# Cross attention: the values of two key tiles multiplied in one run of products

## The chip, the core and the metric

The kernel runs on one core of a Trainium2 chip. The core has TensorE (PE, products; PEld is its load of weights), VectorE (DVE), ScalarE (ACT), GpSimd (POOL) and SyncE (SP, which issues transfers); each works through a queue of its own, and they wait for one another on semaphores. The metric is the device time of one execution in microseconds.

## What is computed

Two decoder layers over x of 8 batches, 256 rows, 512 columns. The part that is changed is the cross attention of the first layer, which treats the 256 rows as channels (16 heads of 16) and the 512 columns as positions:

```
q = Wq·layernorm(x) + bq;  k = Wk·ctx + bk;  v = Wv·ctx + bv
dot = einsum('bhdt,bhds->bhts', q, k) / sqrt(16)
dot = mask * dot - (1 - mask) * 1e6
amap = softmax(dot, axis=-1) * mask
out = einsum('bhts,bhds->bhdt', amap, v);   x = x + out
```

Ahead of it stands a linear recurrence; behind it a mixture of experts, causal self attention, an attention over channels and a second mixture. They are not touched.

## The kernel before

Cross attention is `cross_attend`, 32 groups of four heads (8 batches, 4 groups each). A group has 512 query and 512 key positions a head, cut into four tiles of 128 (`S_TILES`). The scores are computed twice. The first time, for the maxima: 16 **max products** (`scores_for_max`, L893, 128x512, bf16) go to three banks of PSUM, and VectorE reduces each to a column of `neg_max` (`maxima`, L967). When a group's 16 columns are there, TensorE transposes them (`max_transpose`, L878), ScalarE copies the result out of one of the same three banks (`read_max`, L1018), and GpSimd splits it in three bf16 rows that are placed under the queries. These maxima are made three groups ahead (`AHEAD`). The second time the maxima are subtracted in the product itself: for each key tile t and each pair of heads `scores` (L910) makes two products into one half of `s2_ps`, and ScalarE takes the exponential of both at once (L1026, 128x1024) into a slot of `probs`.

Then the **values**: for each key tile t, four products (L902), one a head, each with 32 columns of weights (16 of the head's values and 16 ones, which give the sums), at four column strips of the array, all over 128 key positions, f32. They add up over the four key tiles in `out_ps`. An f32 product has two passes and leaves two records, so a run of values shows as 8 records in the trace. After the fourth tile ScalarE copies `out_ps` to `total` (`read_out`, L1012). Once a batch VectorE inverts the sums (`inverse`, L972 and L974), and GpSimd divides and adds the residual.

The order is written out by hand in `batch` on TensorE. A group is four steps, t = 0 to 3, and each is: a score pair (heads 0 and 1), in step 1 the transposition, a max product, a score pair (heads 2 and 3), a max product, the values of the key tile before (step 0: tile 3 of the group before), two max products. The waits that matter:

- a max product waits until the bank that it writes has been read: the max product three places back, or, for the seventh of a group, the transposed maxima (the transposition takes the fifth place among 17 that go round the three banks);
- a score pair waits for the exponential that read its half of `s2_ps`, two exponentials back;
- values of tile t wait for both exponentials of that tile, and tile 0 also for `read_out` of the group before;
- an exponential waits for its score pair, and for the values that read the slot of `probs` it overwrites, of which there are four: two key tiles.

In the last three groups there are no more maxima to make, so a step is two score pairs and the values.

Of the kernel before, what the change touches and what calls it, by code (L numbers as in the profile page):

```python
# [19 lines left out]
ACT = mybir.ActivationFunctionType  # L20
# [6 lines left out]
P = 128  # L27
B, T, D = 8, 256, 512
# [409 lines left out]
GROUP = 4  # L438
GROUPS = HEADS // GROUP
S_TILES = D // P  # L440
# [270 lines left out]
def cross_attend(nc, x_in, mask_den, q_parts, k_parts, q_mask, k_mask, v_aug, inverses, ident_dram, x_out):  # L711

    AHEAD = 3
    SLOTS = 2 * GROUPS
# [7 lines left out]
    with Stage(nc, "xatt") as st:  # L722
# [7 lines left out]
        m_res = st.sb("m_res", [TILES, P])  # L730
        m_full = st.sb("m_full", [TILES, P])
        m_part = [st.sb(f"m_part{s}", [TILES, PARTS, P], BF16) for s in range(2)]
        probs = st.sb("probs", [P, 4, 2, D])
        total = [st.sb(f"total{s}", [P, GROUPS, D]) for s in range(2)]
        den = st.sb("den", [P, GROUP * GROUPS * D // P])
        inv = st.sb("inv", [P, GROUPS, D])
# [46 lines left out]
        with nc.Block() as block:  # L783
# [79 lines left out]
            @block.tensor  # L863
            def _(pe):
                pe.sem_inc(mT_full, 2)
                pe.sem_inc(out_full, 2)
                pe.wait_ge(loaded, 16)

                def stacks(b, s, slot):

                    turn = 1 + slot // SLOTS
                    pe.wait_ge(stacks_in[slot % SLOTS], 8 * LOADS_A_STEP * (b - s) + 16 * LOADS_A_STEP * turn)

                def max_transpose(m, g):

                    pe.wait_ge(max_done, 2 + TILES * m + 2)
                    bank = s1_bank(g, MAX_AT)
                    nc.tensor.transpose(s1_ps[0:TILES, bank, 0:P], neg_max[(g + 1) % 2][:], ident[:]).then_inc(mT_full, 1)  # L878

                def scores_for_max(m, g, slot, j):  # L880
                    job = j if j < MAX_AT else j + 1
                    if not isinstance(m, int) or m > 0 or j >= S1:
                        if job >= S1:
                            freed = j - S1 + 1 if job > MAX_AT + S1 or job < MAX_AT else j - S1 + 2
                        else:
                            freed = ((-1, 0, -2) if g == 0 else (-2, -1, 0))[job]
                        if job == MAX_AT + S1:
                            if not isinstance(m, int) or m > 0:
                                pe.wait_ge(mT_read, m)
                        else:  # L890
                            pe.wait_ge(max_done, 2 + TILES * m + freed)
                    h, t = j // S_TILES, j % S_TILES
                    nc.tensor.matmul(s1_ps[:, s1_bank(g, job)], q[slot][0:MAX_ROW, h, t * P:(t + 1) * P],  # L893
                                     k[slot][0:MAX_ROW, h, :], start=True, stop=True).then_inc(s1_full, 1)

                def values(n, slot, t):
                    pe.wait_ge(exp_done, 2 + UNITS * n + 2 * t + 2)
                    if t == 0:
                        pe.wait_ge(out_read, n + 1)
                    for h in range(GROUP):  # L900
                        at = slice(32 * h, 32 * h + 32)
                        mm = nc.tensor.matmul(out_ps[at, :], v[slot][:, t, at], probs[:, 2 * (t % 2) + h // 2, h % 2],  # L902
                                              start=(t == 0), stop=(t == S_TILES - 1), tile_position=(0, 32 * h))
                    mm.then_inc(out_full, 1)

                def scores(n, slot, t, pair):
                    pe.wait_ge(exp_done, UNITS * n + 2 * t + pair + 1)
                    for r in range(2):
                        h = 2 * pair + r
                        mm = nc.tensor.matmul(s2_ps[:, pair, r], k[slot][0:DEPTH, h, t * P:(t + 1) * P],  # L910
                                              q[slot][:, h, :], start=True, stop=True)
                    mm.then_inc(s2_full, 1)

                def batch(b, s, first):
                    known = isinstance(b, int)
                    for g in range(GROUPS):
                        n = GROUPS * b + g
                        slot = GROUPS * s + g
                        m, mg, m_slot = n + AHEAD, (g + AHEAD) % GROUPS, (slot + AHEAD) % SLOTS
                        ahead = not known or m < N_GROUPS  # L920
                        if ahead:
                            stacks(b, s, slot + AHEAD)
                        pe.wait_ge(m_loaded, 16 * PARTS * (n + 1))
                        for t in range(S_TILES):
                            scores(n, slot, t, 0)
                            if t == 1 and (ahead or m == N_GROUPS):
                                if ahead:
                                    max_transpose(m, mg)
                                else:
                                    last_transpose()  # L930
                            if ahead:
                                scores_for_max(m, mg, m_slot, 4 * t)
                            scores(n, slot, t, 1)
                            if ahead:
                                scores_for_max(m, mg, m_slot, 4 * t + 1)
                            if t > 0:
                                values(n, slot, t - 1)
                            elif not first or g > 0:
                                values(n - 1, (slot - 1) % SLOTS, S_TILES - 1)
                            if ahead:  # L940
                                scores_for_max(m, mg, m_slot, 4 * t + 2)
                                scores_for_max(m, mg, m_slot, 4 * t + 3)

                def last_transpose():
                    pe.wait_ge(max_done, 2 + TILES * N_GROUPS)
                    nc.tensor.transpose(s1_ps[0:TILES, s1_bank(0, MAX_AT), 0:P], neg_max[1][:], ident[:]).then_inc(mT_full, 1)

                for m in range(AHEAD):
                    stacks(0, 0, m)
                    for j in range(TILES):  # L950
                        if m > 0 and j == MAX_AT:
                            max_transpose(m, m)
                        scores_for_max(m, m, m, j)
                by_batch(pe, batch, 3)
                values(N_GROUPS - 1, SLOTS - 1, S_TILES - 1)

            @block.vector
            def _(dve):
# [41 lines left out]
            @block.scalar  # L1000
            def _(act):
                rows = P // (GROUP * GROUPS)
                for n in range(GROUP * GROUPS):
                    act.dma_start(m_den[n * rows:(n + 1) * rows], mask_den).then_inc(m_den_loaded, 16)
                act.sem_inc(exp_done, 2)
                act.sem_inc(out_read, 1)

                def read_out(b, s, g):
                    act.wait_ge(out_full, 2 + S_TILES * (GROUPS * b + g + 1))
                    if g == 0:  # L1010
                        act.wait_ge(x_done, b + 1)
                    nc.scalar.activation(total[s][:, g], out_ps[:], ACT.Copy).then_inc(out_read, 1)  # L1012

                def read_max(m, g):

                    act.wait_ge(mT_full, 2 + m + 1)
                    act.wait_ge(mT_split, m)
                    nc.scalar.activation(m_full[:], s1_ps[0:TILES, s1_bank(g, MAX_AT), 0:P], ACT.Copy).then_inc(mT_read, 1)  # L1018

                def batch(b, s, first):  # L1020
                    for g in range(GROUPS):
                        n = GROUPS * b + g
                        for u in range(UNITS):
                            act.wait_ge(out_full, S_TILES * n + u // 2 + 1)
                            act.wait_ge(s2_full, UNITS * n + u + 1)
                            nc.scalar.activation(probs[:, u % 4], s2_ps[:, u % 2], ACT.Exp).then_inc(exp_done, 1)  # L1026
                            if u == 2 and (not isinstance(b, int) or n + AHEAD <= N_GROUPS):
                                read_max(n + AHEAD - 1, (g + AHEAD) % GROUPS)
                            if u == 1:
                                if g > 0:  # L1030
                                    read_out(b, s, g - 1)
                                elif not first:
                                    read_out(b - 1, 1 - s, GROUPS - 1)

                for m in range(AHEAD - 1):
                    read_max(m, m + 1)
                by_batch(act, batch, 3)
                read_out(B - 1, 1, GROUPS - 1)

# [1344 lines left out]
```

## Time and profile before

| | us |
|---|---|
| median of 3 runs | 2037.8 (2036.83 to 2038.59) |
| the profiled execution | 2034.35 |
| its span, first to last instruction | 2032.7 |
| cross attention in it, about | 342 to 713 |

The rows further down are of the profiled execution. A row of the timeline gives the start, the time from the first record's start to the last one's end, the engine, the line, the operation, the tiles and how many like instructions in a row it stands for; in brackets the idle time before it and what ended that. Products overlap: the next one starts while the one before still runs out, so what a product holds TensorE for is read from start to start.

### The profile page before, as it was taken

What the parts mean: (1) busy time and instruction counts of PE and PEld (TensorE: products, weight loads), DVE (VectorE), ACT (ScalarE), POOL (GpSimd) and SP (SyncE); (2) the same over time, 40 slices, a digit from 0 to 9 for tenths busy, and PEclk for the clock granted to TensorE, in tenths of its full rate; (3) what the DMA queues carried; (4) which work ended last, traced back from release to release, by engine and by line L of the source; (5) the groups of instructions that cost most, each with busy time, mean ns of one, the idle gap of its engine ahead of it and who ended that gap; (6) DMA issues with size and microseconds to landing.
All of it is one profiled execution on the core that took longest, in us unless ns stands there. A gap on an engine that the chain in (4) does not pass through costs nothing. (4 is left out here: it accounts for less than half of the span.)

```text
span 2032.7 us, 37977 instructions
## 1 busy us (share of the span) xinstructions
PE 1774.1 (87%) x13228; PEld 1106.6 (54%) x13228; DVE 974.9 (48%) x1877; ACT 650.8 (32%) x1181; POOL 501.3 (25%) x622
## 2 busy tenths in 40 slices
PE   6994857999999915999949999987979999999987
PEld 5882421222222214788847677653434448888876
DVE  4566967888888444122224455545654211111111
ACT  3561431777777811422211111101211102222211
POOL 1001334244444311322221212200010112333342
PEclk9996985999999956999979999988989999999999
DMA  3014879587885266344321111104242027485662
GB/s 127 13 40 171 265 244 172 111 129 125 140 136 83 44 191 235 131 149 155 99 84 33 41 36 46 36 12 161 93 138 106 21 73 213 109 241 148 151 134 37
DMA packets 137205, 237.35 MB, mean 117 GB/s; under 512 B 24240, under 2 KB 70248, under 8 KB 136480
## 3 DMA queue, kind: packets, MB, share of 16 engines
q1 hardware_dynamic: 93520, 149.30, 28.9%
q0 software_dynamic: 24208, 61.59, 12.2%
q10 hardware_dynamic: 19392, 25.43, 3.5%
q8 instruction: 41, 0.67, 0.1%
q14 instruction: 44, 0.36, 0.1%
HBM read 166.04 MB, written 69.57 MB: 116 GB/s over the span
## 5 line engine op out<-in xcount | busy, mean ns | idle before, releaser
L1928 PEld LDWEIGHTS moe_gu_ps<-moe_xsT,moe_wgu 128*128 128x128 f32 (+1 forms) x3104 | 359.0, 188 | 44.4 <-issue 43.3
L1928 PE MATMUL moe_gu_ps<-moe_xsT,moe_wgu 128*128 128x128 f32 (+1 forms) x3104 | 362.1, 276 | 5.1 <-issue 4.5
L967 DVE TENSOR_REDUCE xatt_neg_max<-xatt_s_ps 128x1 f32<-128x512 f32 x512 | 318.6, 684 | 70.9 <-PE xatt_s_ps L893 70.6
L1026 ACT ACTIVATE xatt_probs<-xatt_s_ps 128x1024 f32<-128x1024 f32 x256 | 251.0, 1020 | 93.8 <-PE xatt_s_ps L910 93.7
L893 PE MATMUL xatt_s_ps<-xatt_k,xatt_q 102*128 102x512 bf16 x512 | 186.3, 406 | 33.9 <-DMA xatt_v<-v_aug 29.9
L2171 DVE TENSOR_TENSOR moe_act_t<-moe_gate,moe_gu_ps 128x128 f32<-128x128 f32 (+1 forms) x194 | 55.5, 287 | 275.8 <-ACT moe_gate L2002 275.8
L1936 PE MATMUL moe_y_ps<-moe_wd,moe_act_t 128*128 128x512 f32 (+1 forms) x388 | 181.4, 598 | 6.1 <-DVE moe_act_t L2171 6.1
L2002 ACT ACTIVATE moe_gate<-moe_gu_ps 128x128 f32<-128x128 f32 (+1 forms) x194 | 53.7, 277 | 388.9 <-PE moe_gu_ps L1928 388.8
L910 PE MATMUL xatt_s_ps<-xatt_q,xatt_k 105*128 105x512 bf16 x512 | 152.8, 381 | 0.8 <-ACT xatt_probs L1026 0.2
L893 PEld LDWEIGHTS xatt_s_ps<-xatt_k,xatt_q 102*128 102x128 bf16 x512 | 40.8, 98 | 196.4 <-DVE xatt_neg_max L967 115.5
L2176 DVE TENSOR_SCALAR moe_y<-moe_y_ps,moe_slot_weight 128x512 f32 x77 | 57.8, 751 | 186.7 <-PE moe_y_ps L1936 164.1
L902 PE MATMUL xatt_out_ps<-xatt_probs,xatt_v 128*32 128x512 f32 x1024 | 136.4, 604 | 0.7 <-ACT xatt_probs L1026 0.7
L2220 POOL DMA_INDIRECT moe_ring<-moe_xn,moe_slot_token x92 | 89.6, 974 | 105.7 <-DVE moe_slot_row L2186 33.3
L1936 PEld LDWEIGHTS moe_y_ps<-moe_wd,moe_act_t 128*128 128x128 f32 (+1 forms) x388 | 68.4, 192 | 63.5 <-issue 38.9
L2236 POOL DMA_INDIRECT out<-moe_y,moe_slot_row x32 | 50.7, 1585 | 176.6 <-DVE moe_y L2176 95.5
L1878 PE MATMUL moe_gu_ps<-moe_ring,moe_wgu 128*128 128x512 f32 (+1 forms) x192 | 86.1, 609 | 1.2 <-ACTq L1976 1.2
L910 PEld LDWEIGHTS xatt_s_ps<-xatt_q,xatt_k 105*128 105x128 bf16 x512 | 48.5, 98 | 64.1 <-ACT xatt_probs L1026 13.6
L1836 PE MATMUL moe_y_ps<-moe_ident,moe_ring 128*128 128x128 f32 x128 | 24.3, 352 | 53.6 <-DMA moe_rw<-in_moe_router 39.7
L1510 PE MATMUL cattn_s_ps<-cattn_xn,cattn_src 128*128 128x512 f32 x128 | 57.9, 607 | 13.0 <-DMA cattn_src<-in_ctx 13.0
L1991 ACT ACTIVATE moe_xs<-moe_ring 128x512 f32 (+1 forms) x81 | 50.3, 621 | 45.1 <-POOLq L2225 33.9
L1214 PE MATMUL sattn_q_ps<-sattn_xT,attn_wq 128*128 128x128 f32 x512 | 63.7, 285 | 0.9 <-ACT sattn_xT L1287 0.9
L293 PE MATMUL lru_gates_ps<-lru_xT,lru_wi 128*128 (+1 forms) x256 | 62.1, 386 | 1.7 <-ACTq L318 1.7
(252 smaller groups left out, 2464.2 us busy)
## 6 DMA issues: line engine op xcount, KB each, us to landing
moe_wd<-in_moe_w_down SPq DMA_DIRECT2D x24, 512.0 KB, 7.4
moe_wgu<-in_moe_w_gate SPq DMA_DIRECT2D x16, 704.0 KB, 5.0
moe_wgu<-in_moe_w_up SPq DMA_DIRECT2D x16, 704.0 KB, 7.5
y_rows<-moe_y POOLq DMA_DIRECT2D x37, 256.0 KB, 2.3
v_aug<-xproj_v_out POOLq DMA_DIRECT2D x8, 1024.0 KB, 5.9
xatt_v<-v_aug SPq DMA_DIRECT2D x32, 256.0 KB
moe_xn<-moe_ring ACTq DMA_DIRECT2D x8, 1024.0 KB, 9.9
k_parts<-xproj_part ACTq DMA_DIRECT2D x16, 384.0 KB, 6.7
```

The costliest lines, as they stand in the source:

```text
L293: mm = nc.tensor.matmul(gates_ps[:, e, g], w[:, c, e * P:(e + 1) * P], xT[:, c, bass.ds(i * STEP, STEP)], start=(c == 0), stop=(c == DC - 1))
L893: nc.tensor.matmul(s1_ps[:, s1_bank(g, job)], q[slot][0:MAX_ROW, h, t * P:(t + 1) * P], k[slot][0:MAX_ROW, h, :], start=True, stop=True).t ...
L902: mm = nc.tensor.matmul(out_ps[at, :], v[slot][:, t, at], probs[:, 2 * (t % 2) + h // 2, h % 2], start=(t == 0), stop=(t == S_TILES - 1), ...
L910: mm = nc.tensor.matmul(s2_ps[:, pair, r], k[slot][0:DEPTH, h, t * P:(t + 1) * P], q[slot][:, h, :], start=True, stop=True)
L967: nc.vector.tensor_reduce(neg_max[g % 2][:, j:j + 1], s1_ps[:, bank], AX.X, ALU.max, negate=True).then_inc(max_done, 1)
L1026: nc.scalar.activation(probs[:, u % 4], s2_ps[:, u % 2], ACT.Exp).then_inc(exp_done, 1)
L1214: mm = nc.tensor.matmul(out[:, m * P:(m + 1) * P], w[:, c, m * P:(m + 1) * P], xT[s][:, c], start=(c == 0), stop=(c == DC - 1))
L1510: mm = nc.tensor.matmul(s_ps[:, e], src[s][:, c, e * P:(e + 1) * P], xn[s][:, c], start=(c == 0), stop=(c == CC - 1))
L1878: mm = nc.tensor.matmul(gu_ps[0:size, 2 * (m % 2) + g], sgu[:, g, c, at:at + size], xT[:, c, b * BLK:(b + 1) * BLK], start=(c == 0), stop= ...
L1928: mm = nc.tensor.matmul(gu_ps[0:size, m, g * P:(g + 1) * P], wgu[s][:, g, c, at:at + size], xsT[:, c], start=(c == 0), stop=(c == DC - 1))
L1936: mm = nc.tensor.matmul(y_ps[:, 0], act_t[0:size, m], wd[s][0:size, m], start=(m == 0), stop=(m == FT - 1))
L2220: pool.indirect_dma_start(ring[:, at:at + D], None, xn_rows[:, :], bass.IndirectOffsetOnAxis(ap=slot_token[:, n:n + 1], axis=0)).then_inc( ...
```

## The change

`values` multiplies two key tiles, t and t + 1, one behind the other: eight products in place of four, after the exponentials of both. It is called in two steps of a group in place of four: in step 2 for tiles 0 and 1, in step 0 for tiles 2 and 3 of the group before. `probs` grows from four slots to eight, one for each exponential of a group, so an exponential now overwrites what the group before left, and waits for the values of that.

```diff
-        probs = st.sb("probs", [P, 4, 2, D])
+        probs = st.sb("probs", [P, UNITS, 2, D])
...
                 def values(n, slot, t):
-                    pe.wait_ge(exp_done, 2 + UNITS * n + 2 * t + 2)
+                    pe.wait_ge(exp_done, 2 + UNITS * n + 2 * t + 4)
                     if t == 0:
                         pe.wait_ge(out_read, n + 1)
-                    for h in range(GROUP):
-                        at = slice(32 * h, 32 * h + 32)
-                        mm = nc.tensor.matmul(out_ps[at, :], v[slot][:, t, at], probs[:, 2 * (t % 2) + h // 2, h % 2],
-                                              start=(t == 0), stop=(t == S_TILES - 1), tile_position=(0, 32 * h))
-                    mm.then_inc(out_full, 1)
+                    for tt in (t, t + 1):
+                        for h in range(GROUP):
+                            at = slice(32 * h, 32 * h + 32)
+                            mm = nc.tensor.matmul(out_ps[at, :], v[slot][:, tt, at], probs[:, 2 * tt + h // 2, h % 2],
+                                                  start=(tt == 0), stop=(tt == S_TILES - 1), tile_position=(0, 32 * h))
+                        mm.then_inc(out_full, 1)
...
-                            if t > 0:
-                                values(n, slot, t - 1)
-                            elif not first or g > 0:
-                                values(n - 1, (slot - 1) % SLOTS, S_TILES - 1)
+                            if t == 2:
+                                values(n, slot, 0)
+                            elif t == 0 and (not first or g > 0):
+                                values(n - 1, (slot - 1) % SLOTS, 2)
...
-                values(N_GROUPS - 1, SLOTS - 1, S_TILES - 1)
+                values(N_GROUPS - 1, SLOTS - 1, 2)
...
-                            act.wait_ge(out_full, S_TILES * n + u // 2 + 1)
+                            if not isinstance(n, int) or n > 0:
+
+                                act.wait_ge(out_full, 2 + S_TILES * (n - 1) + u // 2 + 1)
                             act.wait_ge(s2_full, UNITS * n + u + 1)
-                            nc.scalar.activation(probs[:, u % 4], s2_ps[:, u % 2], ACT.Exp).then_inc(exp_done, 1)
+                            nc.scalar.activation(probs[:, u], s2_ps[:, u % 2], ACT.Exp).then_inc(exp_done, 1)
```

On TensorE in the loop, from one run of values on, the program before has these rows (L902 are values, L893 max products, L910 score products):

```order
L902 MATMUL xatt_out_ps<-xatt_probs,xatt_v 32x512 x4
L893 MATMUL xatt_s_ps<-xatt_k,xatt_q 128x512 x2
L910 MATMUL xatt_s_ps<-xatt_q,xatt_k 128x512 x2
L893 MATMUL xatt_s_ps<-xatt_k,xatt_q 128x512
L910 MATMUL xatt_s_ps<-xatt_q,xatt_k 128x512 x2
L893 MATMUL xatt_s_ps<-xatt_k,xatt_q 128x512
L902 MATMUL xatt_out_ps<-xatt_probs,xatt_v 32x512 x4
```

The changed program has these on TensorE at the same place (values are now L904, score products L912):

```order
L904 MATMUL xatt_out_ps<-xatt_probs,xatt_v 32x512 x8
L893 MATMUL xatt_s_ps<-xatt_k,xatt_q 128x512 x2
L912 MATMUL xatt_s_ps<-xatt_q,xatt_k 128x512 x2
L893 MATMUL xatt_s_ps<-xatt_k,xatt_q 128x512
L912 MATMUL xatt_s_ps<-xatt_q,xatt_k 128x512 x2
L893 MATMUL xatt_s_ps<-xatt_k,xatt_q 128x512 x3
L912 MATMUL xatt_s_ps<-xatt_q,xatt_k 128x512 x2
L893 MATMUL xatt_s_ps<-xatt_k,xatt_q 128x512
L912 MATMUL xatt_s_ps<-xatt_q,xatt_k 128x512 x2
L893 MATMUL xatt_s_ps<-xatt_k,xatt_q 128x512
L904 MATMUL xatt_out_ps<-xatt_probs,xatt_v 32x512 x8
```

Between two runs of values there stood four max products and two score pairs; now eight and four. Nothing else changes place.

In the last three groups the program before has on TensorE:

```order
L910 MATMUL xatt_s_ps<-xatt_q,xatt_k 128x512 x4
L902 MATMUL xatt_out_ps<-xatt_probs,xatt_v 32x512 x4
L910 MATMUL xatt_s_ps<-xatt_q,xatt_k 128x512 x4
L902 MATMUL xatt_out_ps<-xatt_probs,xatt_v 32x512 x4
L910 MATMUL xatt_s_ps<-xatt_q,xatt_k 128x512 x4
```

And the changed one there, on TensorE:

```order
L904 MATMUL xatt_out_ps<-xatt_probs,xatt_v 32x512 x8
L912 MATMUL xatt_s_ps<-xatt_q,xatt_k 128x512 x8
L904 MATMUL xatt_out_ps<-xatt_probs,xatt_v 32x512 x8
L912 MATMUL xatt_s_ps<-xatt_q,xatt_k 128x512 x8
L904 MATMUL xatt_out_ps<-xatt_probs,xatt_v 32x512 x8
```

Four score pairs stand there between two runs of values in place of two.

## Rows read from the trace of the kernel before

**Rows 1.** The page, busy time, share of the span and instructions, each engine.

```profile
PE 1774.1 (87%) x13228; PEld 1106.6 (54%) x13228; DVE 974.9 (48%) x1877; ACT 650.8 (32%) x1181; POOL 501.3 (25%) x622
```

**Rows 2.** Busy time by stretch: stretch, length, engines, granted clock, DMA share, GB/s.

```profile
400.00:500.00 100.00, 99.02 (x552) 29.55 (x550) 86.48 (x142) 72.20 (x86) 41.20 (x60) 1.00 0.76 125
```

**Rows 3.** Waits from 343 to 712 us: us in total, times, longest.

```profile
ACT xatt_probs L1026 <- PE xatt_s_ps L910: 93.7, 117, 1.2
DVE xatt_neg_max L967 <- PE xatt_s_ps L893: 47.3, 111, 0.6
```

**Rows 4.** Timeline of TensorE, one step of the loop: start, us, instructions.

```profile
398.65 0.60 PE L893 MATMUL xatt_s_ps<-xatt_k,xatt_q 102*128 102x512 bf16 x2
399.09 0.60 PE L910 MATMUL xatt_s_ps<-xatt_q,xatt_k 105*128 105x512 bf16 x2
399.53 0.38 PE L893 MATMUL xatt_s_ps<-xatt_k,xatt_q 102*128 102x512 bf16 x1
399.75 0.60 PE L910 MATMUL xatt_s_ps<-xatt_q,xatt_k 105*128 105x512 bf16 x2
400.18 0.38 PE L893 MATMUL xatt_s_ps<-xatt_k,xatt_q 102*128 102x512 bf16 x1
400.49 1.06 PE L902 MATMUL xatt_out_ps<-xatt_probs,xatt_v 128*32 128x512 f32 x8
401.49 0.60 PE L893 MATMUL xatt_s_ps<-xatt_k,xatt_q 102*128 102x512 bf16 x2
```

**Rows 5.** Timeline, that run's weight loads and its second passes (cut at 401.2).

```profile
400.49 0.16 PEld L902 LDWEIGHTS xatt_out_ps<-xatt_probs,xatt_v 128*32 128x32 f32 x8 [0.43 <-issue]
...
400.94 0.61 PE L902 MATMUL xatt_out_ps<-xatt_probs,xatt_v 128*32 128x512 f32 x4
```

**Rows 6.** Timeline of TensorE, f32 products of another stage, two cuts of one stream.

```profile
1390.57 5.74 PE L1510 MATMUL cattn_s_ps<-cattn_xn,cattn_src 128*128 128x512 f32 x13
...
1390.57 12.18 PE L1510 MATMUL cattn_s_ps<-cattn_xn,cattn_src 128*128 128x512 f32 x28
```

**Rows 7.** Timeline, reductions, the inverse, and a max product that waited.

```profile
399.08 2.48 DVE L967 TENSOR_REDUCE xatt_neg_max<-xatt_s_ps 128x1 f32<-128x512 f32 x4 [0.35 <-PE xatt_s_ps L893]
...
401.92 1.29 DVE L967 TENSOR_REDUCE xatt_neg_max<-xatt_s_ps 128x1 f32<-128x512 f32 x2 [0.35 <-PE xatt_s_ps L893]
...
402.66 0.10 PEld L893 LDWEIGHTS xatt_s_ps<-xatt_k,xatt_q 102*128 102x128 bf16 x1 [0.63 <-DVE xatt_neg_max L967]
...
403.12 0.54 DVE L972 RECIPROCAL xatt_den<-xatt_den 128x64 f32<-128x64 f32 x1
...
403.81 0.22 DVE L974 TENSOR_TENSOR xatt_den<-xatt_den,xatt_m_den 128x64 f32<-128x64 f32 x1
```

**Rows 8.** Timeline of TensorE and ScalarE, behind a run, the step with the transposition.

```profile
392.67 0.60 PE L893 MATMUL xatt_s_ps<-xatt_k,xatt_q 102*128 102x512 bf16 x2
...
393.11 0.60 PE L910 MATMUL xatt_s_ps<-xatt_q,xatt_k 105*128 105x512 bf16 x2
...
393.55 0.27 PE L878 MATMUL xatt_s_ps<-xatt_ident,xatt_neg_max 128*16 128x128 f32 x1
393.75 1.02 ACT L1026 ACTIVATE xatt_probs<-xatt_s_ps 128x1024 f32<-128x1024 f32 x1 [0.34 <-PE xatt_s_ps L910]
...
393.85 0.39 PE L893 MATMUL xatt_s_ps<-xatt_k,xatt_q 102*128 102x512 bf16 x1
...
394.67 0.25 ACT L1018 ACTIVATE xatt_m_full<-xatt_s_ps 16x128 f32<-16x128 f32 x1
```

**Rows 9.** Timeline of TensorE, two transpositions, 27 groups apart.

```profile
358.58 0.27 PE L878 MATMUL xatt_s_ps<-xatt_ident,xatt_neg_max 128*16 128x128 f32 x1
...
676.11 0.27 PE L878 MATMUL xatt_s_ps<-xatt_ident,xatt_neg_max 128*16 128x128 f32 x1
```

**Rows 10.** Timeline of TensorE in the last three groups, one group apart.

```profile
693.10 1.33 PE L910 MATMUL xatt_s_ps<-xatt_q,xatt_k 105*128 105x512 bf16 x4
...
701.62 0.39 PE L910 MATMUL xatt_s_ps<-xatt_q,xatt_k 105*128 105x512 bf16 x1
```

## The prediction, made before the changed kernel was run

> **What bounds the kernel now.** Only cross attention (342 to 713 us of the span) is touched, so its views were read first. In the page's first line TensorE is busy most of the span, ScalarE a third [rows 1]. The stretch view shows who sets the pace there: of 100 us in the loop it is busy 99.02, at the full granted clock, VectorE 86.48 and ScalarE 72.20 [rows 2]. The waits of the stage agree: ScalarE and VectorE wait for TensorE's products, 93.7 and 47.3 us in total [rows 3]. So the loop runs at TensorE's pace. But VectorE is only 14% below it and shares three banks with it, which matters below.
>
> The timeline gives one step of TensorE [rows 4]: two max products 0.44 us, a pair of score products 0.44, a max product 0.22, a score pair 0.43, a max product and the way into the run of values 0.31, the run 1.00. That is 401.49 − 398.65 = 2.84 us. The run's second passes start 0.45 after its first (400.94 against 400.49) [rows 5], and 0.55 later comes the next max product.
>
> **What joining removes.** A plain bf16 product holds TensorE 0.22 us; the last one ahead of a run holds it 0.31, so the way in costs 0.09. A run of its own then costs 0.09 + 0.45 + 0.55 = 1.09, and two cost 2.18. In a joined run the four products of the first key tile are followed by four on the same column strips. What stands between them, the seam, is in no row. Bounds: a stream of f32 products of 512 columns with new weights each time advances 0.43 us a pass ((12.18 − 5.74) / 15 products) [rows 6]; at the other end the seam is a whole way out and in, 0.55 + 0.09 = 0.64. I take 0.43, the row it is nearest to, because the four loads of the second passes already lie under the first ones: all eight loads of a run are done within 0.16 us of its start [rows 5]. A joined run is then 0.45 + 0.43 + 0.43 + 0.55 = 1.86, with the way in 1.95, and saves 0.23. There are 64 of them (32 groups, two each): **−14.7 us, if TensorE never waits.**
>
> The Trainium skill's page "TensorE: Matmul & The Clock Gate", Part 3, "The mechanism", says that weight loads overlap products in flight only when their row groups differ; here all use the same 128 rows. By that rule the second tile's loads would stand bare at the seam, near 0.64, and the sum would be rival B's. The eight loads of [rows 5], under products on the same rows, speak against it.
>
> **What joining adds: waits.** No semaphore waits for anything later than before: the joined run asks for the exponentials that the score pair ahead of it asked for. The eight slots of probabilities end a dependence that cost nothing. What is new is that TensorE gives VectorE and ScalarE nothing for 1.86 us instead of 1.00, twice a group, and then must do eight max products in the 3.6 us between. Let R be the start of the first max product behind a joined run.
>
> *Half 1, key tiles 2 to 0 of the next group.* The reduction of a max product starts 0.43 us after it (398.65, 399.08), the next ones follow at 0.60, each takes 0.68, and TensorE restarts 0.05 after one ends (401.92 + 0.69 = 402.61, 402.66) [rows 7]. VectorE is dry at R: a half's eight reductions, 0.60 apart from R + 0.43, end at R + 0.43 + 7 × 0.60 + 0.68 = R + 5.31, half a microsecond ahead of the next R as it comes out below. So the third reduction behind R starts at R + 0.43 + 1.20 = R + 1.63 and ends at R + 2.31; its bank is wanted by the sixth max product. TensorE would be there at R + 0.44 + 0.44 + 0.22 + 0.43 + 0.22 + 0.22 = R + 1.97, but goes at R + 2.36: a wait of 0.38 us. Behind it: 0.22 + 0.44 + 0.22 + 0.43 + 0.31 = 1.62 to the next run, 1.86 for it. Half 1 lasts 2.36 + 1.62 + 1.86 = 5.84 us; before, two steps of 2.84 make 5.68. **+0.16.**
>
> *Half 2, with the transposition.* The order of work of [rows 8] stays, only without a run in its second step. From R: max products 0.44, scores 0.44, the transposition 0.30, then 0.22, 0.44 and 0.22, so TensorE reaches the seventh max product of the group at R + 2.06. That one takes the bank of the transposed maxima, freed by ScalarE's copy, which stands behind an exponential: exponential at R + 1.08 (393.75 − 392.67), copy 0.92 later, 0.25 long, plus 0.05: R + 2.30. A wait of 0.24, which the run of values covered before. To the next run 0.44 + 0.44 + 0.22 + 0.43 + 0.31 = 1.84, the run 1.86: 6.00. Before: 2.84 + 2.84 + 0.30 = 5.98. **+0.02.** ScalarE's copy of the finished outputs, now later, is hidden: it starts when the run ends, 0.60 long, a good microsecond before the next scores are ready.
>
> A full group goes from 11.66 to 11.84 us. One thing is given back: once a batch VectorE does the inverse of the sums (403.21 to 404.03) [rows 7], which cost TensorE time before; now its 0.82 us fall in the dry time (0.53 ahead of R and 0.43 behind it). From transposition 358.58 to 676.11 [rows 9] lie 27 groups, 317.5 us; after, 27 × 11.84 = 319.7. **+2.2**, and +0.1 for the group on the way out.
>
> *The tail.* The last three groups have no max products, and ScalarE paces them: 8.52 us a group (693.10 to 701.62) [rows 10], 4.26 a half. After: the first exponential behind R at R + 0.64 (393.11 to 393.75), the second 0.92 later, each 1.02 long [rows 8]. The fourth score pair waits for the second: R + 0.64 + 0.92 + 1.02 + 0.05 = R + 2.63; two products and the way in 0.53; the run 1.86: 5.02. The old order kept ScalarE fed between single runs; that cover is gone. 6 × (5.02 − 4.26) = **+4.6 us.**
>
> Sum: 2.2 + 0.1 + 4.6 = **+6.9 us**. The profiled execution (2034.35 us with what lies around its span of 2032.7) would become 2041.3; against the median of the runs, 2037.8, I predict **2044.7**. Loads, POOL's split and the residual have a group or more of lead, so 0.9 us later costs them nothing.
>
> **Rivals.**
> - *A, faster: stock covers the gap.* If at each run's start all three banks were full, VectorE would have 1.8 us of work, neither wait in the loop would appear, and a group would cost 11.66 − 0.46 = 11.20: 27 groups 302.4, so −15.1, with the tail's +4.7 −10.4: 2027.4. It decides at 0.38 us: the third reduction must end that much earlier. Against it: the gap before a reduction behind a single run is already 0.35 us [rows 7]. Chance 0.10.
> - *Same: the waits are there, but half the size.* 0.31 us less a group is 27 × 0.31 = −8.4 from the forecast: 2036.3. It needs shorter links between engines than the rows show. Chance 0.17.
> - *B, the seam is as dear as two runs.* 0.21 us more for each of 64 runs, in the loop and the tail: +13.1 to 13.4, 2057.9. For it: no row shows the seam. Chance 0.13.
> - That the change doesn't do what it says is ruled out: the order shows the eight products in one piece.
>
> **How the numbers follow.** The forecast has 0.60. With the seam at 0.45 instead of 0.43 it gives about 2047, with each link between engines 0.04 shorter about 2042; its own range is 2040 to 2051. The range reaches to the half-sized waits below and to B above, 2036 to 2058; A is left out. About 0.2%, or 4 us, can be told from no change. Slower: forecast and B, 0.73 (some of each may fall either side); same 0.16; faster 0.11.
>
> **What would show it.** Right: runs of values of 16 records and some 1.9 us on TensorE; a wait for VectorE of about 0.4 us ahead of a max product in half 1 and one for ScalarE's copy of the maxima of about 0.2 us in half 2; transpositions 11.8 us apart and no longer uneven at the batch's edge; the last three groups 10 us each; VectorE idle for about 1 us around each run's end. Wrong: transpositions under 11.5 us apart (A), a step of 0.6 us between the second and third pass of a run (B), or a tail that stays at 8.5 us a group, which would put the time near no change.

## The result, and the profile after

The changed kernel takes 2049.65 us (median of 5 runs, 2044.81 to 2051.61) against 2037.8 (2034.68 to 2038.59): a ratio of 1.0058, 95% interval 1.0041 to 1.0074. It is slower by 11.9 us; 2044.7 was predicted. The profiled execution is the slowest of the five, 2051.61 us, its span 2050.0; the kernel before was profiled at 2034.35, below all five of its runs, so the two profiles differ by more than the medians.

The marks of the stage in the changed kernel's timeline: first score product, the transpositions that answer to [rows 9], the last one, the last copy of outputs.

```profile
344.08 0.64 PE L912 MATMUL xatt_s_ps<-xatt_q,xatt_k 105*128 105x512 bf16 x1
...
361.55 0.27 PE L878 MATMUL xatt_s_ps<-xatt_ident,xatt_neg_max 128*16 128x128 f32 x1
...
686.40 0.27 PE L878 MATMUL xatt_s_ps<-xatt_ident,xatt_neg_max 128*16 128x128 f32 x1
...
697.54 0.27 PE L948 MATMUL xatt_s_ps<-xatt_ident,xatt_neg_max 128*16 128x128 f32 x1
...
727.36 0.60 ACT L1014 ACTIVATE xatt_total<-xatt_out_ps 128x512 f32<-128x512 f32 x1 [2.04 <-PE xatt_out_ps L904]
```

Beside the same marks of the kernel before (342.71, 358.58, 676.11, 686.89, 712.60):

| us | before | after | difference | predicted |
|---|---|---|---|---|
| first score to first mark | 15.9 | 17.5 | +1.6 | 0 |
| 27 groups | 317.5 | 324.9 | +7.3 | +2.2 |
| last group with max products | 10.8 | 11.1 | +0.4 | +0.1 |
| tail | 25.7 | 30.4 | +4.7 | +4.6 |
| stage | 369.9 | 383.9 | **+14.0** | +6.9 |

What is left of the 17.3 us between the two profiled executions lies outside the stage, in code that is the same: 1.4 us ahead of it and 1.9 behind. Behind the stage the programs of this study differ by some us from run to run (1315.8 to 1322.0), so that part is not the change's. Nor is all of the first row: in e1 further down, whose program is the same up to the tail, that stretch is 16.7 us.

The stretch view of 400 to 500 us, to be read against [rows 2], and the waits of the stage, against [rows 3]:

```profile
400.00:500.00 100.00, 96.41 (x545) 31.25 (x544) 82.25 (x137) 70.00 (x82) 43.31 (x65) 1.00 0.73 123
```

```profile
PEld xatt_s_ps L893 <- DVE xatt_neg_max L969: 108.6, 241, 0.9
ACT xatt_probs L1030 <- PE xatt_s_ps L912: 88.6, 124, 6.3
...
DVE xatt_neg_max L969 <- PE xatt_s_ps L893: 60.8, 62, 1.5
```

TensorE fell from 99.0% busy to 96.4, VectorE from 86.5 to 82.3 and ScalarE from 72.2 to 70.0: all three now have more gaps. VectorE waits less often and longer (62 times, 60.8 us; 111 times, 47.3 us before). TensorE's weight loads wait longer for VectorE, 108.6 us in place of the 94.2 of the kernel before:

```profile
PEld xatt_s_ps L893 <- DVE xatt_neg_max L967: 94.2, 154, 0.8
```

Half 1 of a group on TensorE, for [rows 4]:

```profile
413.12 1.92 PE L904 MATMUL xatt_out_ps<-xatt_probs,xatt_v 128*32 128x512 f32 x16
414.98 0.61 PE L893 MATMUL xatt_s_ps<-xatt_k,xatt_q 102*128 102x512 bf16 x2
415.42 0.60 PE L912 MATMUL xatt_s_ps<-xatt_q,xatt_k 105*128 105x512 bf16 x2
415.86 0.38 PE L893 MATMUL xatt_s_ps<-xatt_k,xatt_q 102*128 102x512 bf16 x1
416.07 0.59 PE L912 MATMUL xatt_s_ps<-xatt_q,xatt_k 105*128 105x512 bf16 x2
416.51 0.64 PE L893 MATMUL xatt_s_ps<-xatt_k,xatt_q 102*128 102x512 bf16 x2
417.35 0.39 PE L893 MATMUL xatt_s_ps<-xatt_k,xatt_q 102*128 102x512 bf16 x1 [0.21 <-DVE xatt_neg_max L969]
417.57 0.60 PE L912 MATMUL xatt_s_ps<-xatt_q,xatt_k 105*128 105x512 bf16 x2
418.01 0.38 PE L893 MATMUL xatt_s_ps<-xatt_k,xatt_q 102*128 102x512 bf16 x1
418.23 0.59 PE L912 MATMUL xatt_s_ps<-xatt_q,xatt_k 105*128 105x512 bf16 x2
418.66 0.38 PE L893 MATMUL xatt_s_ps<-xatt_k,xatt_q 102*128 102x512 bf16 x1
418.97 1.92 PE L904 MATMUL xatt_out_ps<-xatt_probs,xatt_v 128*32 128x512 f32 x16
```

The run holds TensorE 414.98 − 413.12 = 1.86 us, and the half lasts 418.97 − 413.12 = 5.85 (5.84 predicted). The sixth max product behind the run starts at 417.35, R + 2.37 (R + 2.36 predicted). Without a wait it would start 0.44 behind the first of the two before it, at 416.95; it waits 0.40, and only 0.21 of that shows as idle, since the product before is still running out.

The same run's weight loads, and VectorE behind it:

```profile
413.12 0.16 PEld L904 LDWEIGHTS xatt_out_ps<-xatt_probs,xatt_v 128*32 128x32 f32 x8 [0.43 <-issue]
413.57 0.13 PEld L904 LDWEIGHTS xatt_out_ps<-xatt_probs,xatt_v 128*32 128x32 f32 x4 [0.30 <-issue]
414.00 0.13 PEld L904 LDWEIGHTS xatt_out_ps<-xatt_probs,xatt_v 128*32 128x32 f32 x4 [0.30 <-issue]
```

```profile
409.41 4.91 DVE L969 TENSOR_REDUCE xatt_neg_max<-xatt_s_ps 128x1 f32<-128x512 f32 x8 [0.60 <-PE xatt_s_ps L893]
415.40 4.87 DVE L969 TENSOR_REDUCE xatt_neg_max<-xatt_s_ps 128x1 f32<-128x512 f32 x8 [1.09 <-PE xatt_s_ps L893]
```

The second tile's loads come in two lots of four, 0.43 apart, each under the pass before: the seam costs a pass, no more. VectorE does eight reductions in a row and is then dry for 1.09 us.

In half 2, the copy of the maxima on ScalarE and the max product on TensorE that waited for it:

```profile
410.98 0.25 ACT L1020 ACTIVATE xatt_m_full<-xatt_s_ps 16x128 f32<-16x128 f32 x1
...
411.28 0.61 PE L893 MATMUL xatt_s_ps<-xatt_k,xatt_q 102*128 102x512 bf16 x2
```

The prediction missed one group in four. On TensorE and VectorE at the edge of a batch:

```profile
397.47 0.27 PE L878 MATMUL xatt_s_ps<-xatt_ident,xatt_neg_max 128*16 128x128 f32 x1
...
403.01 3.68 DVE L969 TENSOR_REDUCE xatt_neg_max<-xatt_s_ps 128x1 f32<-128x512 f32 x6 [1.09 <-PE xatt_s_ps L893]
...
404.96 0.39 PE L893 MATMUL xatt_s_ps<-xatt_k,xatt_q 102*128 102x512 bf16 x1 [0.20 <-DVE xatt_neg_max L969]
...
405.23 0.60 PE L912 MATMUL xatt_s_ps<-xatt_q,xatt_k 105*128 105x512 bf16 x2
...
406.15 0.39 PE L893 MATMUL xatt_s_ps<-xatt_k,xatt_q 102*128 102x512 bf16 x1 [0.32 <-DVE xatt_neg_max L969]
...
409.86 0.27 PE L878 MATMUL xatt_s_ps<-xatt_ident,xatt_neg_max 128*16 128x128 f32 x1
421.70 0.27 PE L878 MATMUL xatt_s_ps<-xatt_ident,xatt_neg_max 128*16 128x128 f32 x1
```

One group lasts 12.39 us (397.47 to 409.86), the next 11.84. In the long one the seventh max product behind the run starts 0.92 us after the scores ahead of it (405.23 to 406.15), where it takes 0.44 elsewhere (417.57 to 418.01): it waits for a reduction once more.

### The profile page after: what moved, and what is told of

It is laid out like the page before. It is cut to its first block and busy times, and to the rows that moved or that the text cites. A ratio compares the mean times of both kernels' runs of the same rounds, so it can differ in the third digit from the quotient of the medians.

```text
span 2050.0 us, 37990 instructions
## 1 busy us (share of the span) xinstructions
PE 1772.5 (86%) x13228; PEld 1116.7 (54%) x13228; DVE 969.5 (47%) x1877; ACT 651.9 (32%) x1181; POOL 500.9 (24%) x622
## 5 line engine op out<-in xcount | busy, mean ns | idle before, releaser
L969 DVE TENSOR_REDUCE xatt_neg_max<-xatt_s_ps 128x1 f32<-128x512 f32 x512 | 313.7, 681 | 84.2 <-PE xatt_s_ps L893 83.9
L893 PE MATMUL xatt_s_ps<-xatt_k,xatt_q 102*128 102x512 bf16 x512 | 187.6, 407 | 42.5 <-DMA xatt_v<-v_aug 29.8
L912 PE MATMUL xatt_s_ps<-xatt_q,xatt_k 105*128 105x512 bf16 x512 | 153.6, 383 | 7.0 <-ACT xatt_probs L1030 4.8
L893 PEld LDWEIGHTS xatt_s_ps<-xatt_k,xatt_q 102*128 102x128 bf16 x512 | 44.4, 98 | 189.7 <-DVE xatt_neg_max L969 129.8
L904 PE MATMUL xatt_out_ps<-xatt_probs,xatt_v 128*32 128x512 f32 x1024 | 123.1, 598 | 1.7 <-ACT xatt_probs L1030 1.7
L912 PEld LDWEIGHTS xatt_s_ps<-xatt_q,xatt_k 105*128 105x128 bf16 x512 | 47.6, 99 | 61.3 <-ACT xatt_probs L1030 14.3
```

Of the source, the lines that this page charges most:

```text
L904: mm = nc.tensor.matmul(out_ps[at, :], v[slot][:, tt, at], probs[:, 2 * tt + h // 2, h % 2], start=(tt == 0), stop=(tt == S_TILES - 1), ti ...
L969: nc.vector.tensor_reduce(neg_max[g % 2][:, j:j + 1], s1_ps[:, bank], AX.X, ALU.max, negate=True).then_inc(max_done, 1)
```

## The experiments

**e1: only the tail has single runs.**

```diff
-                            if t == 2:
+                            if not ahead and t > 0:
+                                values(n, slot, t - 1, 1)
+                            elif not ahead and m > N_GROUPS:
+                                values(n - 1, (slot - 1) % SLOTS, 3, 1)
+                            elif t == 2:
                                 values(n, slot, 0)
```

> Only the last three groups go back to single runs of values; the loop keeps the joined ones. In the changed kernel's trace the stretch from the last transposition (697.54 us) to the end of the last copy of outputs (727.96) is 30.4 us, in the kernel before 25.7 (686.89 to 712.60). Theory T (joined runs starve ScalarE where nothing else stands between them): that stretch falls back to 25.3 to 25.8 us and the whole time by about 4.7 us; groups in the loop stay at 11.85 and 12.39 us. Rival F (the tail is longer because joining itself costs products): it stays at 30 us.

Its last transposition and last copy of outputs:

```profile
697.30 0.28 PE L952 MATMUL xatt_s_ps<-xatt_ident,xatt_neg_max 128*16 128x128 f32 x1
...
722.09 0.60 ACT L1018 ACTIVATE xatt_total<-xatt_out_ps 128x512 f32<-128x512 f32 x1 [1.19 <-PE xatt_out_ps L904]
```

722.69 − 697.30 = 25.4 us: theory T holds. The whole time is 2045.03 us, ratio 1.0041 (1.0027 to 1.0055) to the kernel before; the loop's 27 groups stay at 324.9.

**e2: the inverse moved into the dry time.**

```diff
                     for j in range(TILES):
+                        if j == 2 and done_batch is not None:
+                            inverse(done_batch)
                         dve.wait_ge(s1_full, TILES * m + j + 1)
```

> The changed kernel with the inverse of the sums moved on VectorE behind the second reduction of the next group, for batches 1 to 6, where VectorE is dry. In the changed kernel one group in four lasts 12.39 us from transposition to transposition in place of 11.85. Theory R (the order of the three banks starts anew at each batch, so the first max product of one group waits one reduction more than elsewhere): that group stays at 12.3 to 12.4 us. Rival I (the inverse, 0.9 us on VectorE, costs it, as the prediction had it for the kernel before): it falls to 11.85 to 11.9 us, and the stage by 6 x 0.5 = 3 us.

The long group is still 12.39 us (transpositions at 395.63 and 408.02), 27 groups are 324.9. The inverse does not make the group long. In the first batch, where there is no inverse yet, the group in which the round of the banks starts anew has the same length: 347.28 to 359.67 in e2, 12.39 us.

**e3 and e4: half the reduction,** in the changed kernel and in the one before.

```diff
-nc.vector.tensor_reduce(neg_max[g % 2][:, j:j + 1], s1_ps[:, bank], AX.X, ALU.max,
+nc.vector.tensor_reduce(neg_max[g % 2][:, j:j + 1], s1_ps[:, bank, 0:D // 2], AX.X, ALU.max,
```

> The changed kernel with reductions over the first 256 of 512 columns only (the maxima are then those of half the keys). A reduction takes about 0.41 us in place of 0.68. Theory D (the loop is longer because VectorE, dry behind a joined run, hands banks back late): the wait of 0.38 us ahead of the sixth max product goes, a full group falls from 11.85 to about 11.66 us, and the one of 12.39 to about 11.66 too, since its extra is a reduction waited for; the wait of 0.25 us for ScalarE's copy of the maxima stays. The stage is about 8 us shorter, the tail stays at 30.4. Rival S (the joined run itself is dear, or TensorE's own order): groups stay at 11.85.

> The kernel before with the same half reductions (the maxima are those of half the keys), so that the two programs can be compared where VectorE is no limit. Theory D: a full group stays at 11.65 us, since TensorE alone sets it; those of 11.96 and 11.82 fall to 11.65 to 11.7, so 27 groups go from 317.5 to about 314.7 us. Joined runs then cost the loop nothing against it and save nothing either, the wait for the copy of the maxima taking what the joins save in the other half. Rival S: it gets no shorter at all.

Transpositions one group apart, of e3 and of e4, and what TensorE then waits for in e3:

```profile
404.96 0.27 PE L878 MATMUL xatt_s_ps<-xatt_ident,xatt_neg_max 128*16 128x128 f32 x1
...
416.63 0.27 PE L878 MATMUL xatt_s_ps<-xatt_ident,xatt_neg_max 128*16 128x128 f32 x1
...
458.92 0.13 PEld L912 LDWEIGHTS xatt_s_ps<-xatt_q,xatt_k 105*128 105x128 bf16 x2 [0.28 <-ACT xatt_probs L1030]
...
459.83 0.11 PEld L912 LDWEIGHTS xatt_s_ps<-xatt_q,xatt_k 105*128 105x128 bf16 x2 [0.55 <-ACT xatt_probs L1030]
```

```profile
406.23 0.27 PE L878 MATMUL xatt_s_ps<-xatt_ident,xatt_neg_max 128*16 128x128 f32 x1
...
417.68 0.27 PE L878 MATMUL xatt_s_ps<-xatt_ident,xatt_neg_max 128*16 128x128 f32 x1
417.80 0.38 PE L893 MATMUL xatt_s_ps<-xatt_k,xatt_q 102*128 102x512 bf16 x1
```

And VectorE in the kernel before, beside [rows 8]:

```profile
393.10 2.52 DVE L967 TENSOR_REDUCE xatt_neg_max<-xatt_s_ps 128x1 f32<-128x512 f32 x4 [0.35 <-PE xatt_s_ps L893]
```

e3: 21 of the 27 groups last 11.67 us, the long ones among them, the others up to 11.93; 27 groups 316.0, the time 2037.09 (ratio 1.0008, 0.9999 to 1.0018). Theory D holds as far as it goes: the wait for VectorE cost the changed loop 9 us. What joining saves is still not seen in e3, since score pairs now wait for ScalarE's exponentials, 0.28 and 0.55 us in half 1.

e4 missed its expectation, and usefully: a full group of the kernel before falls from 11.65 to 11.45, 27 groups to 311.6, the time to 2028.71 (ratio 0.9958, 0.9944 to 0.9971). So the loop before was not TensorE's alone. [rows 8] show where: after the transposition the next max product starts 0.30 us later (393.55, 393.85). In e4 that is 0.12 (417.68, 417.80); the rest was a wait for the reduction that had begun at 393.10, behind a run.

So VectorE alone is not what joining costs. A joined group is longer than one with single runs by 0.20 us with whole reductions (11.85 against 11.65) and by 0.22 with halved ones (11.67 against 11.45); the 27 groups still differ by 4.4 us. A faster VectorE shortens both kernels, and ScalarE's waits take the place of VectorE's in the joined one.

**e5: the copy of the maxima ahead of the third exponential.**

```diff
-                            if u == 2 and (not isinstance(b, int) or n + AHEAD <= N_GROUPS):
-                                read_max(n + AHEAD - 1, (g + AHEAD) % GROUPS)
...
+                                if not isinstance(b, int) or n + AHEAD <= N_GROUPS:
+                                    read_max(n + AHEAD - 1, (g + AHEAD) % GROUPS)
```

> The changed kernel with ScalarE's copy of the transposed maxima moved ahead of the third exponential of the group, so that the seventh max product does not find its bank held. Theory W (half 2 pays for the copy that stood behind an exponential): the wait of 0.25 us for the copy goes, but the copy now waits for the transposition and holds the exponential back, so a full group falls only to about 11.78 us from 11.85. Rival G (that wait is the main thing the joined order lost): it falls to 11.60.

Mixed: in the first batch, which is written out, groups are 11.78 us as theory W has it, in the loop 11.88 (transpositions at 407.58 and 419.46); 27 groups 325.0. Rival G falls either way: taking this one wait away gives nothing, since a score pair then waits for an exponential (0.33 us ahead of 410.12). The 0.1 between loop and written-out batch shows on ScalarE: in three groups of four in the loop it starts the copy 0.39 us after the transposition (407.58, 407.96), in the written-out batch 0.31. Why it starts later is open.

**e6 and e7: the order made anew,** for joined runs with single ones in the tail, and for single runs with four slots (with e5's edit). The new order of a group, e7's:

```diff
+                    tops(0)
+                    scores(n, slot, 0, 0)
+                    scores(n, slot, 0, 1)
+                    tops(1, 2)
...
+                        values(n - 1, (slot - 1) % SLOTS, 3)
+                    tops(3)
+                    scores(n, slot, 1, 0)
+                    max_transpose(m, mg)
+                    scores(n, slot, 1, 1)
+                    tops(4, 5, 6)
+                    values(n, slot, 0)
```

`tops` makes the max products named. e6 has, from a run on: 2, scores, 3, transposition, 4, scores, 5 and 6, scores, 7 and 8, scores, 9, scores, 10 and 11, the next run.

> Joined runs, with the max products placed anew: the score pairs of a half come early behind a run, and the second half has two max products and a score pair fewer ahead of its run, so that VectorE and ScalarE are less dry; the last three groups have single runs. Theory D (what joining loses is the feeding of VectorE and ScalarE, not the products): a full group 11.62 us in place of 11.85, the long one about 12.2 in place of 12.39, the tail 25.4; the whole time within 2 us of the kernel before, so joined runs can be made harmless by order and still do not win, since VectorE and ScalarE together set the half. Rival S (the joined run itself is dear): groups stay above 11.8 and the time above 2043 us.

> The kernel before, with single runs and four slots, and only the order changed: two or three max products right ahead of each run of values, so that VectorE has a stock during it, and the copy of the maxima ahead of the third exponential. Theory D carried on: TensorE loses 0.18 us a group, and 0.31 + 0.17 once a batch, to VectorE even before, so a full group falls from 11.65 to about 11.48 us, the long ones too, 27 groups from 317.5 to about 310 us, and the whole time by about 7.5 us, to 0.996 of the kernel before. Rival P (TensorE is the only limit in the loop, as its 99% busy time says): no change.

e7's transpositions eight groups apart, and its stretch:

```profile
396.59 0.27 PE L878 MATMUL xatt_s_ps<-xatt_ident,xatt_neg_max 128*16 128x128 f32 x1
...
488.51 0.27 PE L878 MATMUL xatt_s_ps<-xatt_ident,xatt_neg_max 128*16 128x128 f32 x1
```

```profile
400.00:500.00 100.00, 99.98 (x567) 30.35 (x565) 88.86 (x146) 73.53 (x87) 42.38 (x63) 1.00 0.78 129
```

e6: full groups 11.65 us, long ones 12.25, the tail 25.4, the time 2037.27 (ratio 1.0013, 1.0003 to 1.0022): joined runs fed in time are nearly harmless, and do not win. **e7 is faster than the kernel before:** 91.92 us for eight groups, 11.49 each, the long ones gone, 27 groups 310.9, the time 2029.29 us, ratio 0.9972 (0.9961 to 0.9983), which is 5.8 us where 7.5 were expected. Rival P falls. e7 changes the order and the place of the copy at once; what each brings by itself was not run.

**e8: TensorE's batches written out.** In place of `by_batch(pe, batch, 3)` stands a plain loop over the eight batches.

> The changed kernel with TensorE's batches written out in place of a loop over pairs of them. Its trace shows 0.1 us more at most batch edges and 0.5 at those where TensorE's loop goes round (12.38 and 12.32 in place of 11.94), 1.3 at the first (13.20). Theory L (TensorE's sequencer, held by the wait ahead of the sixth max product, takes the branch only after it): the groups of 12.38 and 12.32 us fall to 11.85 to 11.95, and the first by about 0.4 or more; about 2 us in all. Rival M (TensorE waits there for the split maxima, which the trace names): they stay.

Theory L holds: the groups of 12.38 and 12.32 us become 11.85 (transpositions at 478.99 and 490.84, against 481.57 and 493.95 in the changed kernel), those of 11.94 too. 27 groups are 323.3. The first group is 12.89 us, down by 0.31 where 0.4 or more was expected. It says nothing of the loop: it is 13.20 in the changed kernel and 12.44 in e1, whose loop is the same.

**e9: an unbroken round of the banks,** with VectorE's and ScalarE's batches written out as well, which the round needs.

```diff
-        def s1_bank(g, job):
-            return ((TILES + 1) * g + job) % S1
+        def s1_bank(m, job):
+            return ((TILES + 1) * m + job) % S1
...
-                            freed = ((-1, 0, -2) if g == 0 else (-2, -1, 0))[job]
+                            freed = (-2, -1, 0)[job]
```

> The changed kernel with the batches of TensorE, VectorE and ScalarE written out, and the three banks of the max products taken in one unbroken round over all groups in place of a round that starts anew with each batch. With TensorE's batches alone written out (e8) three groups in four lasted 11.85 us and one 12.39. Theory R (the broken round makes the first max product of one group wait for one reduction more, 0.60 us): all groups last 11.85 us, 27 of them 320.0 in place of 323.3. Rival N (something else at that place, such as the inverse of the sums together with the residual): the 12.39 stay.

```profile
397.27 0.27 PE L878 MATMUL xatt_s_ps<-xatt_ident,xatt_neg_max 128*16 128x128 f32 x1
...
409.18 0.27 PE L878 MATMUL xatt_s_ps<-xatt_ident,xatt_neg_max 128*16 128x128 f32 x1
...
421.09 0.27 PE L878 MATMUL xatt_s_ps<-xatt_ident,xatt_neg_max 128*16 128x128 f32 x1
```

Theory R holds: the rows are the long group and the next one, both 11.91 us; no 12.39 is left, and the first group is 11.89. That VectorE's and ScalarE's batches are written out as well is not the reason: e2's group of 12.39 us in the first batch lies where all three engines are written out. All groups are 0.06 longer than in e8, though, so 27 of them take 321.7 and not 320.0. This shows on ScalarE too: its exponential behind the transposition starts 0.26 us after it where ScalarE's batches are written out (all of e9, and 361.55 to 361.81 in the changed kernel's first batch) and 0.20 in its loop (409.86 to 410.06, and so in e8).

## Why the prediction was right, and where not

- **The direction: right, and so are the two waits that it rests on.** TensorE waits 0.40 us for VectorE in half 1 (0.38 predicted) and 0.24 for ScalarE's copy in half 2, and they eat up more than joining saves. What the prediction did not have is that other waits stand behind these: with VectorE out of the way joining costs as much as with it (e3 against e4), and with the copy out of the way a group is no shorter (e5).
- **The seam: right, 0.43 us.** The second tile's loads, on the same 128 rows, lie under running passes, so rival B is not borne out. Nor is the sentence on row groups that the prediction cites from the Trainium skill, "TensorE: Matmul & The Clock Gate", Part 3, "The mechanism"; the same section also lets a load into the background weight buffer go ahead, and that these rows do not speak against.
- **Half 1 and half 2: right.** A full group is 11.84 to 11.85 us (11.84 predicted). In half 2 the seventh max product of the group starts 0.46 us after the sixth (410.82, 411.28), where 0.22 is usual.
- **The tail: right,** +4.7 for +4.6 (e1). A half of it lasts 5.09 us (702.32 to 707.41, 5.02 predicted).
- **"One thing is given back ... the inverse": wrong.** This is the step that failed. The uneven groups before (11.96 and 11.82) were put down to VectorE's inverse. The larger part, 0.31 us a batch, came from the banks: 68 places a batch do not divide by three, so the round starts anew and one max product waits for one reduction more. In the row read for it, 402.66 [rows 7], TensorE waits for a reduction that ended at 402.61, before the inverse began. (For the kernel before this is read from that row; the runs that show it, e2 and e9, are of the changed kernel.) Only the smaller part, 0.17 us in the group that follows, stands behind the inverse, and it did go. Joining does not hide the larger one; it raises it to 0.54 us a batch, 3.3 in the 27 groups. So −2.7 us was counted (317.5 less 27 × 11.66) where +0.4 was due (3.3 less six times 0.31 + 0.17).
- **"No semaphore waits for anything later": true, but not enough.** Behind the new wait of half 1 on TensorE's queue stand the batch's end and the loop's branch, which had been worked off under a run of values. That costs 1.5 us in the 27 groups (e8). The prediction did not name what is queued there. Of the +1.6 us ahead of the 27 groups, which it put at nothing, half a microsecond is in a first group of 12.39 us (e2, whose program is the same there) against 11.92 before; the rest changes from run to run (13.20 in the changed kernel's profile, 12.44 to 12.89 in e1, e5 and e8), and its cause is open.
- The sum: 27 × 0.09 us, what a full group of 11.85 is over the mean of 11.76 before, gives 2.4; with 3.3 and 1.5 that is the +7.3 of the table to 0.1. The forecast had +2.2 there. So it is partly luck that 2049.65 lies within its own range of 2040 to 2051: that was meant for a dearer seam and shorter links, not for the terms that were missing. One figure in it is a slip: a seam of 0.45 adds 64 × 0.02 = 1.3 us, which is 2046, not about 2047.
- **"The loop runs at TensorE's pace": too strong.** It lost 0.2 us a group to VectorE already (e4), hidden in 99.02% busy; VectorE stood 13% below it in [rows 2], not 14. The Trainium skill, "Trainium Kernel Development and Optimization", Performance Expectations, calls matmul busy time a bad metric for how close a kernel is to roofline, because matmuls are pipelined. The traces agree that it hides such waits: e7 is at 99.98%, one point more, and 6.6 us (2%) shorter over 27 groups.

## What to carry to other kernels

Where two engines share a few banks and the second is nearly as busy as the first (VectorE 13% below TensorE here), lengthening the first one's other work can starve the second: count the stock in the banks against the new gap before counting the products saved. If one wait is taken away, look for the next one behind it. Order did here what joining did not, with two or three max products right ahead of each run. Read the waits of the weight loads beside the busy time, since a wait shorter than a product's run-out does not show in it, and look at what a new wait holds up behind it, loop branches among it.

## What was not expected of the hardware

- The going round of TensorE's loop was free behind a run of values (11.65 us a group in the kernel before), and cost about 0.45 us behind a wait (12.38 against 11.94 us; 11.85 with the loop written out).
- The transposition holds TensorE 0.12 us from start to start where nothing is waited for, not the 0.30 that stood in the rows.
- Groups in written-out batches lasted 11.90 us and in the loop 11.85, with the same work; e5 has it the other way round, 11.78 and 11.88. It is ScalarE that starts at another time, an exponential 0.26 against 0.20 us after the transposition, and the copy in e5 0.31 against 0.39; the reason stays open.
